# Attention with routed experts: weights laid out by the host, batch 0 split by VectorE, and GpSimd's powers moved to the head of its turn

**Profiler page.** How to read it: one execution, slowest core, us unless ns; L and a number is a source line. 1 busy time by engine, 2 the same in 40 slices (tenths; PEclk the granted TensorE clock), 3 DMA queues, 4 the chain that set the end, 5 groups by cost and what they waited for, 6 DMA issues and landing times.

```text
span 760.6 us, 28623 instructions
## 1 busy us (share of the span) xinstructions
PE 672.7 (88%) x7125; PEld 586.0 (77%) x7126; DVE 589.6 (78%) x1838; ACT 566.5 (74%) x1539; POOL 569.1 (75%) x711
## 2 busy tenths in 40 slices
PE   3499899899998998999898894599999999999995
PEld 2377777777777777777676773499999999999994
DVE  1489999999999999999999994366666666666663
ACT  3378888888888888888888773377777777777772
POOL 4655878878788787878878646278878788788786
PEclk9999999999999999999999996699999999999998
DMA  2876756465574655646465651245555555555553
GB/s 52 203 180 169 207 138 166 129 155 151 133 178 125 149 141 147 164 124 168 128 146 154 168 150 54 63 65 73 69 66 69 70 68 71 63 69 69 63 70 39
DMA packets 105676, 88.76 MB, mean 117 GB/s; under 512 B 12440, under 2 KB 90912, under 8 KB 105632
## 3 DMA queue, kind: packets, MB, share of 16 engines
q1 hardware_dynamic: 80960, 68.95, 35.9%
q0 software_dynamic: 24096, 19.03, 19.0%
q10 hardware_dynamic: 576, 0.27, 0.1%
HBM read 51.87 MB, written 36.32 MB: 116 GB/s over the span
## 4 chain that ended last, share of the span: by engine, by line
PE 47%; issue 14%; DVE 13%; DMA 10%; POOL 9%; SPq 3%; DVEq 1%; ACT 1%; POOLq 0%; ACTq 0%
PE psS L1150 8%; PE psT L1150 8%; PE psR L1162 7%; PE psQ L1162 7%; DMA kp<-qk_parts 5%; DVE pT L834 4%; PE psO L1023 3%; PE psQ L1057 3%; DMA qk_parts<-parts 3%; PE psS L999 3%; DVE nmax L795 3%; PE psT L1008 2%; SPq L470 2%; POOL routed_rows L579 2%; DMA out<-yw,xr 1%
## 5 line engine op out<-in xcount | busy, mean ns | idle before, releaser
L631 POOL DMA_INDIRECT out<-yw,xr x136 | 211.4, 1554 | 66.5 <-issue 30.0
L651 ACT ACTIVATE ex<-psS,nmax 128x256 f32<-128x256 f32 x512 | 215.4, 476 | 54.2 <-DVE nmax L795 48.6
L795 DVE TENSOR_REDUCE nmax<-psS 128x2 f32<-128x512 f32 x256 | 174.1, 680 | 34.9 <-PE psS L999 34.1
L579 POOL DMA_INDIRECT routed_rows<-rows,posi x128 | 127.1, 993 | 61.5 <-issue 27.9
L834 DVE SCALAR_TENSOR_TENSOR pT<-adj_in,psT 128x512 f32<-128x512 f32 x256 | 171.4, 670 | 0.6 <-PE psT L1008 0.6
L1008 PE MATMUL psT<-ident,ex 128*128 128x128 f32 x1024 | 156.2, 275 | 0.0
L961 DVE TENSOR_SCALAR hT<-psT,b1T 128x128 f32<-128x128 f32 x272 | 83.0, 347 | 83.0 <-PE psT L1150 80.8
L1008 PEld LDWEIGHTS psT<-ident,ex 128*128 128x128 f32 x1024 | 121.0, 142 | 5.1 <-DVE pT L834 0.9
L999 PE MATMUL psS<-kp,qp 96*128 96x256 bf16 x512 | 99.7, 276 | 22.1 <-DMA kp<-qk_parts 18.7
L1023 PE MATMUL psO<-pT,vaug 128*32 128x128 f32 x2048 | 82.6, 279 | 25.7 <-DVE pT L834 25.1
L735 ACT ACTIVATE hT<-psS,b1T 128x128 f32<-128x128 f32 x272 | 83.7, 358 | 8.9 <-issue 5.5
(11 more groups left out here) (157 smaller groups left out, 1121.4 us busy)
## 6 DMA issues: line engine op xcount, KB each, us to landing
qk_parts<-parts SPq DMA_DIRECT2D x32, 384.0 KB, 2.7
xr<-routed_rows SPq DMA_DIRECT2D x136, 65.0 KB, 2.0
adj_in<-in_adj_t SPq DMA_DIRECT2D x32, 256.0 KB, 3.4
qp<-qk_parts SPq DMA_DIRECT2D x32, 192.0 KB
kp<-qk_parts SPq DMA_DIRECT2D x32, 192.0 KB
xin<-in_x SPq DMA_DIRECT2D x32, 128.0 KB, 3.5
qp<-qk_parts SPq DMA_DIRECT2D x32, 128.0 KB
kp<-qk_parts SPq DMA_DIRECT2D x32, 128.0 KB
```

Source lines behind the costliest of these rows:

```text
L579: g.indirect_dma_start(xs, bass.IndirectOffsetOnAxis(ap=posi[:, q, k:k + 1], axis=0), rows[:, q, c, s, :], None).then_inc(s_sc[q], DMA)
L631: g.indirect_dma_start(out, bass.IndirectOffsetOnAxis(ap=xr[:, v, D:D + 1].bitcast(U32), axis=0), yw[:, v, :], None, compute_op=ALU.add).t ...
L651: ins = s.activation(ex[:, m % 2, j * N:(j + 1) * N], psS[:, m % 2, j * N:(j + 1) * N], ACT.Exp, bias=nmax[:, m % 4, j:j + 1])
L795: v.tensor_reduce(nmax[:, (m + 2) % 4, :], psS[:, m % 2, :].rearrange("p (j k) -> p j k", j=2), AX.X, ALU.max, negate=True).then_inc(s_max, 1)
```

**Starting point.**

| what | value |
|---|---|
| median of 3 runs | 763.81 us (763.69 to 763.9) |
| profiled execution: time, span | 762.36 us, 760.6 us |
| busy share of the span: PE, DVE, ACT, POOL | 88%, 78%, 74%, 75% |
| stretch 200 to 300 us, busy us: PE, DVE, ACT, POOL | 90.42, 95.79, 85.24, 82.28 |
| stretch 0 to 30 us, busy us: PE, DVE, ACT, POOL | 9.84, 4.91, 8.80, 19.39 |

**Reference program.**

```python
# x: (32, 256, 128); adj: (32, 256, 256)
def gnn(s):                              # s = layernorm(x)
    q, k, v = heads(s @ Wq.T), heads(s @ Wk.T), heads(s @ Wv.T)
    scores = einsum('bhqd,bhkd->bhqk', q, k) / sqrt(16) + log(adj + 1e-6)
    return merge(softmax(scores) @ v) @ Wo.T + bo
x = x + gnn(layernorm(x))

def ffn(s):                              # s = layernorm(x)
    top, idx = top_k(s @ Wg.T + bg, 2)
    p = softmax(top)
    # for each expert e that a token chose, with its share p_e:
    return sum(p_e * (relu(s @ W1[e].T + b1[e]) @ W2[e].T + b2[e]))
x = x + ffn(layernorm(x))
```

**Modification.** The host hands over the attention weights transposed (q and k with their columns regrouped by depth) and the gate's weights transposed, so one load brings four weights, and the transposes at the start are gone; VectorE only scales Wq. Gate weights and biases are loaded behind the second batch's xin, under a semaphore of their own. VectorE, not GpSimd, makes parts two and three of batch 0; ScalarE's queue issues batch 0's kp loads, SyncE's its qp loads. GpSimd computes the first norm's powers (rstd) ahead of the scatter in each turn, and VectorE takes that norm's statistics a turn earlier, in groups 5 and 7 instead of 1 and 3. The product that selects the places (possel) moves from the end of group 7 to behind the maximum of group 0 in the next turn.

```diff
 SyncE
             def small_weights():
-                for k, w in enumerate((Wq, Wk, Wv, Wo)):
-                    sp.dma_start(w_raw[:, k, :], w).then_inc(s_w, DMA)
-                sp.dma_start(wg_raw[:, :], Wg).then_inc(s_w, DMA)
-                sp.dma_start(bo_bc[:, :], bo.unsqueeze(0).broadcast_to([P, D])).then_inc(s_w, DMA)
-                sp.dma_start(bg_bc[:, :], bg.unsqueeze(0).broadcast_to([P, E])).then_inc(s_w, DMA)
+                sp.dma_start(wT[:, :, :], Wt.rearrange("p (k o) -> p k o", k=4)).then_inc(s_w, DMA)
+
+            def gate_and_bias():
+                sp.dma_start(wgT[:, :], Wgt).then_inc(s_wb, DMA)
+                sp.dma_start(bo_bc[:, :], bo.unsqueeze(0).broadcast_to([P, D])).then_inc(s_wb, DMA)
+                sp.dma_start(bg_bc[:, :], bg.unsqueeze(0).broadcast_to([P, E])).then_inc(s_wb, DMA)
...
+                if isinstance(b, int) and b == -3:
+                    gate_and_bias()
...
                         for dst, at in ((qp, 0), (kp, 2 * PARTS - n)):
+                            if isinstance(b, int) and b == -2 and dst is kp:
+                                continue
 GpSimd
             def body(b, i, par):
+                if has(b, 3, NB):
+                    _, q = use(i, par, 3)
+                    ge_apart(pool, s_ln, b + 4)
+                    link(g.tensor_scalar(var_e[:, :], mv[:, q, :, 1], LN_EPS, None, ALU.add))
+                    link(g.tensor_tensor(rstd[:, q, :], var_e[:, :], neg_half[:, :], ALU.pow))
+                    link(g.tensor_tensor(shift[:, q, :], mv[:, q, :, 0], rstd[:, q, :], ALU.mult))
+                    g.tensor_tensor(shift[:, q, :], shift[:, q, :], minus1[:, :], ALU.mult).then_inc(s_rstd, 1)
                 if has(b, -3, NB):
...
-                if has(b, 3, NB):
-                    h, q = use(i, par, 3)
-                    ge_apart(pool, s_ln, b + 4)
...
-                if has(b, 2, NB):
+                if has(b, 2, NB) and has(b, 1, NB):
                     h, q = use(i, par, 2)
+                    if isinstance(b, int) and b == -1:
+                        pool.wait_ge(s_parts, 1)
 ScalarE
+                    if m == 5 and isinstance(b, int) and b == -1:
+                        act.wait_ge(s_store[0], DMA)
+                        row = 0
+                        for n in PRODUCTS:
+                            src = parts_dram[0].rearrange("s (d h) t -> (s d) h t", h=HEADS)
+                            at = 2 * PARTS - n
+                            act.dma_start(kp[row:row + n * HD, 0],
+                                          src[at * HD:(at + n) * HD]).then_inc(s_pack[0], DMA)
+                            row += n * HD
 VectorE
             def small_weights():
-                dve.wait_ge(s_wt, 1)
...
+                dve.wait_ge(s_w, DMA)
+                v.tensor_scalar(wT[:, 0, :], wT[:, 0, :], float(HD) ** -0.5, None, ALU.mult).then_inc(s_wts, 1)
+
+            def split_first():
+                dve.wait_ge(s_qk, 1)
+                link.count(v.tensor_tensor(halves(rest), halves(qk), part_of(0, 0), ALU.subtract))
+                link(v.tensor_tensor(part_of(0, 1), halves(qk), part_of(0, 0), ALU.subtract))
+                v.tensor_tensor(part_of(0, 2), halves(rest), part_of(0, 1), ALU.subtract).then_inc(s_parts, 1)
...
                     if m == 0 and end:
...
+                        dve.wait_ge(s_rin, b - 2)
+                        link.count(v.tensor_tensor(possel[:, :, :, :], onehot[:, :, :, :],
+                                                   posn[:, qe, 0:NC, :].unsqueeze(2).broadcast_to([P, NC, SLOTS, E]),
+                                                   ALU.mult))
...
-                    if m == 1 and front:
-                        ge_apart(dve, s_ln, b + 3)
-                        ge_apart(dve, s_xin[q3], DMA * (h3 + 1))
+                    if m == 5 and front:
+                        ge_apart(dve, s_ln, b + 4)
+                        ge_apart(dve, s_xin[q4], DMA * (h4 + 1))
...
-                    if m == 3 and front:
+                    if m == 7 and front:
                         link.after_apart()
+                        ge_apart(dve, s_rstd, b + 3)
...
                     if m == 7 and last:
-                        dve.wait_ge(s_rin, b - 1)
-                        link.count(v.tensor_tensor(possel[:, :, :, :], onehot[:, :, :, :],
...
+                    if isinstance(b, int) and b == -2 and m == GR - 1:
+                        split_first()
 TensorE
-            for k in range(4):
-                t_.transpose(psS[:, 0, k * P:(k + 1) * P], w_raw[:, k, :], ident[:, :])
-            t_.transpose(psX[:, 0:E], wg_raw[:, :], ident[0:E, 0:E]).then_inc(s_wt, 1)
-            pe.wait_ge(s_wts, 5)
+            pe.wait_ge(s_wts, 1)
```

More of the change, by code:

```diff
@@ L112, in __call__, with adj_moe_kernel @@
         return (self.word >> (3 * (u + off + 1))) & 7
-def adj_moe_kernel(nc, x, adj_t, Wq, Wk, Wv, Wo, bo, Wg, bg, W1t, b1t, W2t, b2, out):
+def adj_moe_kernel(nc, x, adj_t, Wt, bo, Wgt, bg, W1t, b1t, W2t, b2, out):
     NB, N, D = x.shape
@@ L168, in adj_moe_kernel @@
         iota_e = sb("iota_e", [P, E])
-        w_raw = sb("w_raw", [P, 4, P])
         wT = sb("wT", [P, 4, P])
-        wg_raw = sb("wg_raw", [E, D])
         wgT = sb("wgT", [P, E])
@@ L271, in adj_moe_kernel @@
         s_b = sem("s_b")
-        s_wt = sem("s_wt")
+        s_wb = sem("s_wb")
         s_wts = sem("s_wts")
@@ L602, in body @@
                     if isinstance(b, int) and b == -3:
-                        pool.wait_ge(s_w, DMA * 7)
+                        pool.wait_ge(s_wb, DMA * 3)
                     pool.wait_ge(s_xin[q], DMA * (h + 1))
@@ L756, in _ @@
             link = Chain(dve, s_dc, s_waited)
-            def by_depth(k):
-                return wT[:, k, :].rearrange("p (d h) -> p h d", h=HEADS), \
-                    psS[:, 0, k * P:(k + 1) * P].rearrange("p (h d) -> p h d", h=HEADS)
             def small_weights():
-                dve.wait_ge(s_wt, 1)
[L765 to L770, removed]
+                dve.wait_ge(s_w, DMA)
[5 more added lines that the diff above has]
+                v.tensor_tensor(part_of(0, 2), halves(rest), part_of(0, 1), ALU.subtract).then_inc(s_parts, 1)
+            dve.wait_ge(s_const, 1)
+            v.tensor_copy(psX[:, N:N + E], iota_e[:, :]).then_inc(s_wts, 1)
             def gate_bias():
@@ L786, in body @@
                 for m in range(GR):
-                    end, last, tail, front = has(b, -3, NB), has(b, -2, NB), has(b, -1, NB), has(b, 3, NB)
+                    end, last, tail, front = has(b, -3, NB), has(b, -2, NB), has(b, -1, NB), has(b, 4, NB)
                     _, qe = use(i, par, -3)
                     _, q2 = use(i, par, -2)
-                    h3, q3 = use(i, par, 3)
+                    h4, q4 = use(i, par, 4)
                     G = b * GR + m
@@ L845, in body @@
                                             AX.X, ALU.add).then_inc(s_pos, 1)
-                    if m == 1 and front:
-                        ge_apart(dve, s_ln, b + 3)
-                        ge_apart(dve, s_xin[q3], DMA * (h3 + 1))
+                    if m == 5 and front:
+                        ge_apart(dve, s_ln, b + 4)
+                        ge_apart(dve, s_xin[q4], DMA * (h4 + 1))
                         for c in range(NC):
-                            link.count(v.bn_stats(stats[:, c, :], xin[:, q3, c * D:(c + 1) * D]))
+                            link.count(v.bn_stats(stats[:, c, :], xin[:, q4, c * D:(c + 1) * D]))
                     if m == 2 and tail:
@@ L855, in body @@
                                         rec[:, :].unsqueeze(2).broadcast_to([P, 16, HD]), ALU.mult).then_inc(s_on, 1)
-                    if m == 3 and front:
+                    if m == 7 and front:
                         link.after_apart()
+                        ge_apart(dve, s_rstd, b + 3)
                         for c in range(NC):
-                            ins = v.bn_aggr(mv[:, q3, c, :], stats[:, c, :])
+                            ins = v.bn_aggr(mv[:, q4, c, :], stats[:, c, :])
                             if c < NC - 1:
@@ L884, in body @@
                     if m == 7 and last:
-                        dve.wait_ge(s_rin, b - 1)
-                        link.count(v.tensor_tensor(possel[:, :, :, :], onehot[:, :, :, :],
-                                                   posn[:, q2, 0:NC, :].unsqueeze(2).broadcast_to([P, NC, SLOTS, E]),
-                                                   ALU.mult))
                         dve.wait_ge(s_gexp, b - 1)
@@ L898, in body @@
                         dve.wait_ge(s_late, 1)
+                        dve.wait_ge(s_wb, DMA * 3)
                         gate_bias()
@@ L983, in _ @@
             t_ = nc.tensor
-            pe.wait_ge(s_w, DMA * 7)
             pe.wait_ge(s_const, 1)
-            for k in range(4):
-                t_.transpose(psS[:, 0, k * P:(k + 1) * P], w_raw[:, k, :], ident[:, :])
```

(13 more changed lines are left out.)

**Effect.** Run time went up by 0.53%.

The changed kernel took 766.8 us (median of 13 runs, 765.51 to 769.83) against 763.9 us before (13 runs, 759.39 to 765.68). The ratio is 1.0053 with a 95% interval of 1.0034 to 1.0072: slower by half a per cent. The profiled execution took 767.12 us, with a span of 765.4 us (760.6 before).

The account below looks back on a forecast made before the run. The prediction took a chain of waits to bound the start and GpSimd to close the steady loop, with VectorE's gaps limiting the gain. It summed 763.8 - 5.5 (start) - 9 (steady part) = 749.3 us, range 740 to 758.

Parts of the forecast that it names:

- The start: Chain of waits up to batch 1's scores, which waited for kp until 40.91 us: 5.5 us carried to batch 1's start.
- Host-laid weights: First step, where TensorE transposes the first normalized batch only at 9.25 us: some 2.5 us taken out.
- VectorE's three operations: Start, batch 0: about 0.65 us each instead of 1.15, so batch 0 is stored about 4 us earlier.
- GpSimd's split of batch 1: Start: without batch 0's split GpSimd reaches its constants sooner, so this split, at 27.26 us before, begins 6 to 7 us earlier.
- The steady turns: Steady part: powers computed before the places arrive fill GpSimd's wait of 6.2 us in 100; 8 to 10 us gained, 9 summed.
- GpSimd closes the loop: Steady part: GpSimd, only 82% busy, waits for places, then computes powers, then splits, and the pack comes late.
- the 1 us forecast: Steady part: powers computed in advance bring GpSimd's split forward by about 1 us a batch.
- VectorE's 2.8 us of waiting for scores: Steady part, per 100 us: taken as the late pack; over about 390 us it bounds the gain at 11 us.
- The prediction's way to slower: Group 5: early statistics find xin not landed, VectorE stops 0.7 us in 30 batches, about 779 us; chance of slower 0.03.
- The places' product: Moved behind a maximum: changes order, not VectorE's work; given nothing by itself.

**Why the prediction was wrong.**

The prediction was 749 us, range 740 to 758, with 5.5 us gained at the start and 9 us in the steady turns. The kernel took 766.8 us, 0.53% slower than before (0.34 to 0.72%).

**The main cause.** The first norm's statistics on VectorE were moved into group 5 of the turn, between group 3's maximum, where VectorE waits for TensorE, and group 7's product, for which TensorE waits. That stretch lies on a loop through both engines which sets the turn of the changed kernel. The steady turn went from 13.42 to 13.72 us, and in the first turns VectorE also stopped for input that had not landed (4.0 us between 36 and 116 us). With the statistics back in groups 1 and 3, and with them GpSimd's powers behind the scatter, the kernel took 755.45 us, 11.3 us less than as changed. With the powers alone back it took 769.59 us, so the statistics did it: between these two kernels nothing else differs, and they are 14.1 us apart. Two more statistics operations cost nothing in group 1 (766.6 us) and 8.4 us in group 5 (775.22 us): the place on VectorE decides, not the amount.

**The start: right.** Some 5.5 us earlier was said for batch 1's scores; they moved from 40.91 to 35.68 us, by 5.2. Host-laid weights gave 9.25 - 6.50 = 2.75 us (2.5 said), VectorE's three operations began 0.61 to 0.72 us apart (0.65 said), and GpSimd's split of batch 1 began 7.1 us earlier (6 to 7 said). With the start alone the kernel took 756.86 us, 5.7 us below the kernel before: nothing is paid back later.

**The steady turns: the step that failed.** The prediction took 9 us from powers that GpSimd would compute while it waits for the places, 6.2 us in 100. There was no such wait to fill. In the kernel before, from 105 to 400 us, the places were ready in each of 22 turns before GpSimd's own operation on the rows had ended; the idle time stands behind that operation, 0.85 to 1.07 us each turn, and was still 6.1 us in 100 after the change. That GpSimd closes the loop fits the traces: it went round in 13.44 us with hardly a wait for another engine, and the turn was 13.42 us. But a new order takes no work from it. The powers ahead of the scatter did bring the split forward by the 1 us forecast (from 4.1 to 3.1 us behind the copy of q and k), and in the changed kernel this was worth 2.8 us by the medians (769.59 us with the powers behind the scatter, 766.8 us ahead of it, with ranges that overlap), not 9.

The size of the 9 us came from a second misreading. VectorE's 2.8 us of waiting for scores in 100 us was taken as the late pack. From 100 to 400 us that wait was 8.6 us in 27 places, and 7.3 us of it stood ahead of group 3's maximum, about 0.3 us in each turn; there VectorE waits for TensorE's work of groups 2 and 3, and no pack is waited for. The late pack shows in TensorE's own wait for kp, 5.6 us in those 300 us; it is gone in the changed kernel's steady turns, which are longer all the same.

**The statistics' move: a cost left out.** The sum has no term for it. VectorE's busy time did not grow (in the steady part it even fell, from 95.8 to 92.8 us in 100). But in group 1 the pair had stood ahead of the 0.30 us wait and filled a part of the slack; moved to group 5 it left 0.69 us of waiting behind and lengthened the loop from 13.11 us, read in turns without a wait for the pack in the kernel that had the statistics and the powers back, to 13.72 us. Of these 0.61 us the mean turn shows 0.30, because the kernel before already went at 13.42 us. The prediction's way to slower named the right operation, but gave 0.7 us of missing input in each of 30 batches as the reason: input not landed stopped VectorE in three early turns, while expert weights were loaded, and in no steady turn.

**The places' product: right, by itself nothing.** With it back at the end of group 7 the kernel took 767.52 us against 766.8 us.

**What stays open.** With the statistics off the loop the mean turn was still 13.42 to 13.43 us, close to the 13.45 us in which GpSimd goes round there. That GpSimd's own work sets it is read from the traces; no kernel that gives GpSimd less to do was tried. Nor was one that has the powers ahead of the scatter and the statistics off the loop; that needs xin to land earlier, as it is issued at about group 2 of the turn. In the early turns the changed kernel lost 3.7 us, about what VectorE waited for input, but no run takes these turns apart.

**What to carry to other kernels.**

In a software pipeline of engines that run in order, an engine that is 96% busy has places where work is free and places where it counts in full. Find both ends of its unbroken stretch, where it waits for the other engine and where the other waits for it, and move work out of that stretch, never into it; a copy of the suspected operation put in either place tells the two apart. Before a wait is put down to a cause, split its sum by place in the turn, and look at what its row names: idle time behind an engine's own operation is no wait for another engine, and work moved into it need not gain anything.

**What the runs showed of the hardware.**

A VectorE operation with two operands in SBUF and a GpSimd operation lengthened each other. GpSimd's 128x2 products lasted 0.19 us, but 0.55 and 0.53 us while VectorE split batch 0 (rows of the changed kernel's timeline):

```profile
8.03 0.19 POOL L578 TENSOR_TENSOR shift<-mv,rstd 128x2 f32<-128x2 f32 x1
...
11.13 0.55 POOL L578 TENSOR_TENSOR shift<-mv,rstd 128x2 f32<-128x2 f32 x1
...
11.75 0.53 POOL L579 TENSOR_TENSOR shift<-shift,minus 128x2 f32<-128x2 f32 x1
```

In the kernel before, possel (the product that selects the places) on VectorE lasted 0.18 to 0.70 us (median 0.33, from 100 to 400 us), and here 0.41 us, until GpSimd's addition ended:

```profile
271.80 0.41 DVE L886 TENSOR_TENSOR possel<-onehot,posn 128x32 f32<-128x32 bf16 x1
```

```profile
271.43 0.73 POOL L605 TENSOR_TENSOR x<-xin,bo_bc 128x256 f32 x1
```

In the same place of the changed kernel's turn, put back there beside other work of GpSimd, it lasted 0.16 us. The Trainium skill, page "SBUF — State Buffer", section "SBUF: two separate sides", says that a VectorE operation with two SBUF inputs and a GpSimd operation that reads SBUF take one pair of ports in turn, and that whoever comes second waits for the whole instruction. The trace agrees: 0.16 against 0.41 us, and 0.19 against 0.55 us. Single turns felt it. In the kernel before, group 3's maximum came 5.77 us after group 7's product where possel lasted 0.19 us, and 237.01 - 230.78 = 6.23 us after it where possel lasted 0.70 us:

```profile
230.78 0.68 DVE L834 SCALAR_TENSOR_TENSOR pT<-adj_in,psT 128x512 f32<-128x512 f32 x1
231.37 0.70 DVE L886 TENSOR_TENSOR possel<-onehot,posn 128x32 f32<-128x32 bf16 x1
...
237.01 0.69 DVE L795 TENSOR_REDUCE nmax<-psS 128x2 f32<-128x512 f32 x1 [0.30 <-PE psS L999]
```

The mean turn did not follow: with the start alone changed, where possel still stood there and lasted up to 0.72 us, it was 13.42 us, and with possel behind group 0's maximum and the statistics and powers back 13.43 us.

In the kernel with the powers alone back TensorE stood idle for 2.61 us up to 94.89 us, after VectorE had stopped for input. The granted clock was then 0.50, its level of 1.2 GHz, in each microsecond from 97 to 103 us, and 1.00 (2.4 GHz) again from 104 us; that turn was 4.7 us longer than the steady one.
